# An attention and expert-bias layer on one core: the token-wise second half for two token tiles at a time, work moved from GpSimd to ScalarE, the last two heads in 32 bits

## The edit

The second half is done for both token tiles of a batch at once: three batches start at turns 28, 40 and 50, the small per-row operations have two columns instead of one, and the expert mix has turns of its own (38, 54, 60). GpSimd gives up the normalisation of the result and the high half of the normalised stream to ScalarE, and the shift of the attention's norm and the product under the mix's epsilon to VectorE; it keeps the deviations, the high half of the chosen weights, two small operations for the mix's shift, and the last addition. The transposing DMA of the stream moves from the fifth turn behind the start to the sixth, and carries both tiles. The preparation of the tokens of batches 2 and 3 and of the router is put a few turns earlier. In the last two units the probabilities, values, sums and output weights are float32, so a product is one float32 matmul and nothing is split; the last group's values are projected in turns 60 and 61 instead of 62. In the last batch the steps of both tiles are done step by step in pairs. Less central hunks are left out.

```diff
-FINISH_FROM = {0: 28, 1: 30, 2: 38, 3: 40, 4: 50, 5: 52}
-
-INSIDE = len(FINISH_FROM)
-
-TURN_MID, ROUTE, TURN_CHOSEN, MIX, STORE = 5, 6, 8, 10, 14
+
+FINISH_FROM = {0: 28, 1: 40, 2: 50}
+MIX_AT = {0: 38, 1: 54, 2: 60}
+
+TURN_MID, ROUTE, TURN_CHOSEN = 6, 6, 9
+
+STORE_AT = {44: 0, 60: 1}
 
 COPY_AT = {ORDER.index((b, HEADS - 1)) + 2: b for b in range(B - 1)}
 
...
+        def pair_stats(dve, who, b, sources):
+            bn6, mv, _, _ = pair_norm[who][lane_of(b)]
+            for i in range(2):
+                nc.vector.bn_stats(bn6[:, i, :], sources[i]).then_inc(stats_of[who], 1)
+            for i in range(2):
+                dve.wait_ge(stats_of[who], 2 * b + i + 1)
+                nc.vector.bn_aggr(mv[:, i, :], bn6[:, i, :]).then_inc(moments_of[who], 1)
+
...
+        def pair_deviations(pool, who, b, eps, scale):
+            _, _, var, rstd = pair_norm[who][lane_of(b)]
             pool.wait_ge(consts_ready, 2)
-            if who == "mix":
-                pool.wait_ge(mix_eps_ready, count)
-            pool.wait_ge(moments_of[who], count)
-            nc.gpsimd.tensor_scalar(var[:, :], mv[:, 1:2], eps, scale, ALU.add, ALU.mult).then_inc(var_of[who], 1)
-            pool.wait_ge(var_of[who], count)
+            pool.wait_ge(moments_of[who], 2 * (b + 1))
+            nc.gpsimd.tensor_scalar(var[:, :], pair_variances(who, b), eps, scale, ALU.add, ALU.mult).then_inc(
+                var_of[who], 1)
+            pool.wait_ge(var_of[who], b + 1)
             nc.gpsimd.tensor_tensor(rstd[:, :], var[:, :], minus_half[:, :], ALU.pow).then_inc(rstd_of[who], 1)
...
-                if step == "attn shift":
-                    _, mv, _, rstd = norm_of[f"attn{lane}"]
-                    pool.wait_ge(rstd_of["attn"], e + 1)
-                    nc.gpsimd.tensor_scalar(attn_shift[lane][:, :], mv[:, 0:1], rstd[:, 0:1], 1.0,
-                                            ALU.mult, ALU.mult).then_inc(attn_shift_ready, 1)
...
-                if step == "h high":
-                    pool.wait_ge(h_ready, e + 1)
-                    nc.gpsimd.tensor_copy(h_parts[lane][:, 0:D], h_sb[lane][:, :]).then_inc(h_high, 1)
...
                 if step == "mix rstd":
-                    inverse_deviation(pool, "mix", lane, mix_eps[lane][:, 0:1], 1.0, e + 1)
-                if step == "norm mix":
-                    _, mv, _, rstd = norm_of[f"mix{lane}"]
-                    pool.wait_ge(rstd_of["mix"], e + 1)
-                    pool.wait_ge(attn_shift_ready, e + 1)
-                    nc.gpsimd.tensor_scalar(mix_shift[:, :], mv[:, 0:1], rstd[:, 0:1], attn_shift[lane][:, 0:1],
-                                            ALU.mult, ALU.add).then_inc(mix_shift_ready, 1)
-                    pool.wait_ge(mix_shift_ready, e + 1)
-                    nc.gpsimd.tensor_scalar(y_n[lane][:, :], y_sb[lane][:, :], rstd[:, 0:1], mix_shift[:, 0:1],
-                                            ALU.mult, ALU.subtract).then_inc(y_normed, 1)
+                    _, _, var, rstd = pair_norm["mix"][lane]
+                    pool.wait_ge(mix_eps_ready, b + 1)
+                    pool.wait_ge(moments_of["mix"], 2 * (b + 1))
+                    nc.gpsimd.tensor_tensor(var[:, :], pair_variances("mix", b), mix_eps[lane][:, :],
+                                            ALU.add).then_inc(var_of["mix"], 1)
+                    pool.wait_ge(var_of["mix"], b + 1)
+                    nc.gpsimd.tensor_tensor(rstd[:, :], var[:, :], minus_half[:, :], ALU.pow).then_inc(
+                        rstd_of["mix"], 1)
+                if step == "mix shift":
+                    pool.wait_ge(rstd_of["mix"], b + 1)
+                    pool.wait_ge(attn_shift_ready, b + 1)
+                    nc.gpsimd.tensor_tensor(mix_mean[lane][:, :], pair_means("mix", b), pair_rstd("mix", b)[:, :],
+                                            ALU.mult).then_inc(mix_mean_scaled, 1)
+                    pool.wait_ge(mix_mean_scaled, b + 1)
+                    nc.gpsimd.tensor_tensor(mix_shift[lane][:, :], attn_shift[lane][:, :], mix_mean[lane][:, :],
+                                            ALU.subtract).then_inc(mix_shift_ready, 1)
                 if step == "output":
-                    pool.wait_ge(y_normed, e + 1)
-                    nc.gpsimd.tensor_tensor(out_sb[:, e, :], y_n[lane][:, :], x_mid[lane][:, :],
+                    pool.wait_ge(y_normed, 2 * (b + 1))
+                    nc.gpsimd.tensor_tensor(out_sb[:, 2 * b:2 * b + 2, :], y_n[lane][:, :, :], x_mid[lane][:, :, :],
                                             ALU.add).then_inc(out_ready, 1)
 
-            STEPS = {1: ("attn rstd", "attn shift"), 3: ("mid rstd",), 4: ("h high",), 7: ("mix eps", "chosen high"),
-                     11: ("mix rstd",), 12: ("norm mix",), 13: ("output",)}
+            STEPS = {1: ("attn rstd",), 3: ("mid rstd",), 8: ("chosen high",)}
+            MIX_STEPS = {2: ("mix rstd", "mix shift"), 5: ("output",)}
...
+            finish(2, "output")
+            finish(3, "attn rstd")
+            finish(3, "mid rstd")
+            finish(3, "mix rstd")
...
+                if step == "h high":
+                    act.wait_ge(h_ready, 2 * (b + 1))
+                    nc.scalar.activation(h_parts[lane][:, :, 0, :], h_sb[lane][:, :, :], ACT.Copy).then_inc(h_high, 1)
...
+                if step == "norm mix":
+                    act.wait_ge(mix_shift_ready, b + 1)
+                    act.wait_ge(y_ready, 2 * b + i + 1)
+                    nc.scalar.activation(y_n[lane][:, i, :], y_sb[lane][:, i, :], ACT.Identity,
+                                         bias=mix_shift[lane][:, i:i + 1],
+                                         scale=pair_rstd("mix", b)[:, i:i + 1]).then_inc(y_normed, 1)
+
+
+            STEPS_AT_START = {7: (("exponentials", 0),)}
+            STEPS_AT_END = {4: (("h high", 0),), 7: (("exponentials", 1),)}
+            MIX_STEPS_AT_END = {4: (("norm mix", 0), ("norm mix", 1))}
...
+            def copy_turned(U):
+                act.wait_ge(probs_turned, tensor_count(U))
+                nc.scalar.activation(last_pT[:, U % 2, :], pT_bank(U)[:, 0:PCOLS], ACT.Copy).then_inc(last_pT_copied, 1)
+
+            def copy_last_values():
+                act.wait_ge(v_projected, UNITS // 2)
+                nc.scalar.activation(last_v[:, :, :, :],
+                                     v_ps[1][:, :].rearrange("p (m h n) -> p m h n", m=2, h=2),
+                                     ACT.Copy, scale=QKV_DOWN).then_inc(last_v_copied, 1)
+
+            def copy_last_sum():
+                act.wait_ge(z_summed, UNITS)
+                nc.scalar.activation(last_z[:, 1, :], z_bank(UNITS - 1)[:, 0:SEQ], ACT.Copy,
+                                     scale=last_scale(UNITS - 1)).then_inc(last_sum_copied, 1)
...
             sums_high(UNITS - 3)
-            pT_high(UNITS - 1)
-            sums_high(UNITS - 2)
-            sums_high(UNITS - 1)
-            for step in ("copy mid", "exponentials", "copy chosen"):
-                for e in (6, 7):
-                    finish(e, step)
+            copy_turned(UNITS - 1)
+            copy_last_sum()
+            finish(2, "norm mix", 0)
+            finish(2, "norm mix", 1)
+            finish(3, "copy mid", 0)
+            finish(3, "copy mid", 1)
+            finish(3, "exponentials", 0)
+            finish(3, "exponentials", 1)
+            finish(3, "copy chosen")
...
+                if step == "attn shift":
+                    dve.wait_ge(rstd_of["attn"], b + 1)
+                    nc.vector.scalar_tensor_tensor(out=attn_shift[lane][:, :], in0=pair_means("attn", b), scalar=-1.0,
+                                                   in1=pair_rstd("attn", b)[:, :], op0=ALU.mult,
+                                                   op1=ALU.mult).then_inc(attn_shift_ready, 1)
...
+            STEPS_IN_MIDDLE = {5: (("h low", 0),), 7: (("strike", 0), ("strike", 1))}
+
+            STEPS_AT_END = {0: (("attn stats", 0),), 1: (("residual", 0), ("residual", 1)), 2: (("mid stats", 0),),
+                            3: (("norm mid", 0), ("norm mid", 1)), 4: (("attn shift", 0),),
+                            6: (("logits", 0), ("negate max", 0), ("top", 0), ("top", 1)),
+                            7: (("choose", 0), ("sum top", 0), ("mix eps", 0)), 8: (("chosen low", 0),)}
+            MIX_STEPS_AT_END = {0: (("mix", 0), ("mix", 1)), 1: (("mix stats", 0),)}
...
+            def copy_next_sum():
+                dve.wait_ge(z_summed, UNITS - 1)
+                nc.vector.tensor_scalar(last_z[:, 0, :], z_bank(UNITS - 2)[:, 0:SEQ], last_scale(UNITS - 2), None,
+                                        ALU.mult).then_inc(next_sum_copied, 1)
...
             sums_low(UNITS - 3)
-            pT_low(UNITS - 1)
-            finish(5, "mix stats")
-            finish(5, "mix moments")
-            sums_low(UNITS - 2)
-            sums_low(UNITS - 1)
...
+            copy_next_sum()
...
```

(146 more changed lines are left out.)

485 lines of the change are left out of this document (227 added, 258 removed).

## What the kernel has to compute

```python
h = layernorm(x)
q, k, v = (einsum('bsd,hed->bhse', h, W) for W in (W_Q, W_K, W_V))
scores = where(causal, -1e9, einsum('bhse,bhme->bhsm', q, k) / sqrt(128))
z = einsum('bhsm,bhme->bhse', softmax(scores), v)
x = x + layernorm(einsum('bhse,hde->bsd', z, W_O))

flat = layernorm(x).reshape(1024, 256)
p = softmax(flat @ router_weight.T + router_bias)
w, idx = top_k(p, 8)
y = flat * w.sum(-1, keepdims=True) + einsum('tk,tkh->th', w, expert_bias[idx])
out = x + layernorm(y.reshape(x.shape))
```

## Where the time went without the edit

| | before |
|---|---|
| median of the runs | 275.63 us |
| time of the profiled execution | 275.34 us |
| its span | 273.4 us |
| TensorE (PE) busy | 254.7 us, 93% |
| GpSimd (POOL) busy | 209.0 us, 76% |
| VectorE (DVE) busy | 198.4 us, 73% |
| ScalarE (ACT) busy | 166.4 us, 61% |
| granted TensorE clock, mean | 0.987 |
| chain that ended last, by engine | PE 55%, POOL 25%, issue 6%, DMA 5%, DVE 5% |

### Its profile

How to read it: one execution, slowest core, us unless ns; L and a number is a source line. 1 busy time by engine, 2 the same in 40 slices (tenths; PEclk the granted TensorE clock), 3 DMA queues, 4 the chain that set the end, 5 groups by cost and what they waited for, 6 DMA issues and landing times.

```text
span 273.4 us, 7131 instructions
## 1 busy us (share of the span) xinstructions
PE 254.7 (93%) x2454; PEld 224.4 (82%) x2454; DVE 198.4 (73%) x690; ACT 166.4 (61%) x481; POOL 209.0 (76%) x384
## 2 busy tenths in 40 slices
PE   7979999999999999999999999799999979999781
PEld 7757999989999999999988998589999758998670
DVE  3785877767768777777777776478866747877785
ACT  3786777767778766666666655256665535665330
POOL 4797777777789777867986779898669998777472
PEclk9999999999999999999999999799999999999997
DMA  7964588862332423253146423234434223534001
GB/s 221 413 196 60 128 218 202 200 136 58 60 61 55 54 50 50 59 61 60 29 83 81 62 59 41 60 76 84 60 64 55 54 50 77 84 65 60 19 22 38
DMA packets 58867, 24.35 MB, mean 89 GB/s; under 512 B 54480, under 2 KB 56784, under 8 KB 58832
## 3 DMA queue, kind: packets, MB, share of 16 engines
q1 hardware_dynamic: 58832, 23.90, 42.0%
HBM read 9.67 MB, written 1.05 MB: 39 GB/s over the span
## 4 chain that ended last, share of the span: by engine, by line
PE 55%; POOL 25%; issue 6%; DMA 5%; DVE 5%; SPq 1%; ACT 1%; POOLq 1%; DVEq 0%
PE qk_ps L1086 19%; PE o_ps L1140 10%; PE v_ps L1102 10%; POOL probs L500 6%; PE s_ps L1060 5%; PE z_ps L1121 5%; POOL expos L489 4%; POOL probs L498 3%; POOL expos L491 3%; DMA pT<-probs 3%; PE s_ps L1057 3%; PE z_ps L1125 2%; DMA w_raw<-in_weights_dram 2%; POOL y_n L462 2%; POOL w_lo L481 1%
## 5 line engine op out<-in xcount | busy, mean ns | idle before, releaser
L875 DVE SCALAR_TENSOR_TENSOR qk_lo<-qk_ps,qk_hi 128x512 f16<-128x512 f32 x63 | 43.6, 692 | 29.8 <-ACT qk_hi L617 29.8
L1086 PE MATMUL qk_ps<-xT_hi,w_hi 128*128 128x256 f16 x252 | 61.9, 273 | 0.3 <-DVE xT_lo L712 0.3
L1086 PE MATMUL qk_ps<-xT_lo,w_hi 128*128 128x256 f16 x252 | 61.8, 273 | 0.0
L500 POOL TENSOR_TENSOR probs<-expos,probs 128x384 f16<-128x384 f32 x62 | 57.0, 920 | 5.3
L489 POOL TENSOR_SCALAR expos<-expos,inv_sum 128x128 f32<-128x128 f32 x63 | 32.9, 522 | 33.5 <-DVE inv_sum L890 31.8
L603 ACT ACTIVATE expos<-neg_scores,neg_max 128x128 f32<-128x128 f32 x64 | 25.7, 402 | 44.1 <-DVE neg_max L857 43.7
L1086 PE MATMUL qk_ps<-xT_hi,w_lo 128*128 128x256 f16 x252 | 48.1, 273 | 0.0
L630 ACT ACTIVATE z_hi<-z_ps 128x256 f16<-128x256 f32 x63 | 24.2, 384 | 33.9 <-PE z_ps L1125 33.6
L617 ACT ACTIVATE qk_hi<-qk_ps 128x512 f16<-128x512 f32 x63 | 37.3, 592 | 7.6 <-PE qk_ps L1086 7.5
L1140 PE MATMUL o_ps<-w_hi,z_hi 128*128 128x256 f16 x128 | 35.1, 274 | 6.2 <-DVE z_lo L882 6.2
L882 DVE SCALAR_TENSOR_TENSOR z_lo<-z_ps,z_hi 128x256 f16<-128x256 f32 x63 | 26.4, 419 | 16.7 <-ACT z_hi L630 16.4
(11 more groups left out here) (177 smaller groups left out, 667.9 us busy)
## 6 DMA issues: line engine op xcount, KB each, us to landing
w_raw<-in_weights_dram SPq DMA_DIRECT2D x16, 512.0 KB, 4.8
out_dram<-out_sb SPq DMA_DIRECT2D x8, 128.0 KB, 1.8
pT<-probs SPq DMA_TRANSPOSE x62, 2.8
x_sb<-in_x_dram SPq DMA_DIRECT2D x3, 256.0 KB, 10.0
x_sb<-in_x_dram SPq DMA_DIRECT2D x2, 128.0 KB, 2.2
eb_sb<-in_expert_b_dram SPq DMA_DIRECT2D x2, 64.0 KB, 8.6
hT<-h_parts SPq DMA_TRANSPOSE x6, 2.5
partsT<-chosen_parts SPq DMA_TRANSPOSE x6, 2.4
```

Of the source, the lines that this page charges most:

```text
L500: nc.gpsimd.tensor_tensor(probs[:, s, PCOLS:2 * PCOLS], expos[:, s, :], probs[:, s, 0:PCOLS], ALU.subtract).then_inc(probs_split, 1)
L875: nc.vector.scalar_tensor_tensor(out=qk_lo[:, U % 2, :], in0=qk_bank(U)[:, :], scalar=QKV_DOWN, in1=qk_hi[:, U % 2, :], op0=ALU.mult, op1= ...
L1086: last = nc.tensor.matmul(qk_bank(U)[:, part * SEQ:(part + 1) * SEQ], w[i][:, h, base + c * P:base + (c + 1) * P], xT[j][:, c, b * SEQ:(b ...
```

## Timing with the edit

Faster: a run takes 2.5% less time than it did.

The changed kernel took 269.11 us, the median of four runs (268.51 to 269.37), beside 276.28 us of the kernel before in the same session: a ratio of 0.9746, 95% interval 0.9711 to 0.9782; the medians lie 7.2 us apart. The median lies in the predicted range, 0.9 us above the 268.2 us forecast. The profiled execution took 269.36 us with a span of 267.3 us, 6.1 us less than the span before; of its kernel's four runs it is among the slowest, while the profiled one of before (275.34 us) was as fast as that kernel's fastest.

A forecast was written before the change was run, and what follows sets the result against it. TensorE sets the pace up to 160 us, then probabilities held in GpSimd's queue delay it. Relieving that gains 6.3 us, the end net 1 us, in all 7.3 us: 268.2 us predicted, range 266.0 to 271.5 us.

The forecast's parts named there:

- GpSimd's queue held the probabilities: From 160 to 180 us, probabilities wait in GpSimd's queue behind second-half steps, among them the normalised result, 1.23 us a tile.
- ScalarE takes the normalisation without becoming the limit: Where TensorE fell behind, ScalarE, busy 8.39 to 12.22 of 20 us, has room for the normalisation moved from GpSimd.
- The middle: 160 to 180 and 220 to 240 us: TensorE regains idle time and lost clock, 6.5 us together, counted as 6.3.
- The end: Last units and output: 1.5 us gained up to the last sum, routing 0.5 us later behind it, net 1 us gained.
- 0.5 us for a float32 matmul of 256 columns: At the end, scaled from four 64-column matmuls at 0.56 us; saves little against three 16-bit matmuls.
- the last batch in pairs: Behind the last sum: pairs gain nothing, and the routing of both tiles starts together, 0.5 us later.
- The rival: Stream's later, doubled transposing DMA holds TensorE some 3 us in three batches; 278 us; slower by over 0.5%: 0.04.

## Looking back

### Why the prediction was right, and where its terms were off

**The main cause: GpSimd's queue held the probabilities, and the change took work out of it.** In the trace GpSimd's instructions follow each other in the order of its program. In the kernel before, three units' probabilities passed it from 160.46 to 177.80 us, between 9 us of the second half's steps; they started 5.0 us apart (3.9 us in the changed kernel), where TensorE takes 3.6 us a unit when nothing holds it. TensorE waited 4.6 us in all for the sums made from them; after the longest of these waits, 1.98 us, its granted clock lay at or near the lower of its two levels (1.2 of 2.4 GHz) for some 3.5 us, so that it was 0.91 over the stretch from 160 to 180 us; and the last unit's scores started 7.3 us later than with the work gone. The change brought GpSimd's second-half work from 12.2 to 4.6 us a batch, the long waits vanished, the clock in that stretch was 1.00, and the kernel took 0.9746 of the time. Five runs vary that load and bear it out. With the two moved steps alone the kernel took 0.9808 of the old time; with the pairs but these two steps left on GpSimd 0.9853 at their old price and 0.9782 at a lower one; with only one GpSimd instruction made 0.67 us shorter 0.9908; and with the new turns but 10.4 us of work a batch on GpSimd, part of it on a spare tile, 1.0016, nothing gained. So the new turns and the earlier preparation of the tokens show no gain of their own here, and the pairs count as far as they take work out of that queue.

**The step "ScalarE takes the normalisation without becoming the limit" held.** ScalarE was busy 12.92 of 20 us in that stretch afterwards, and paid 0.586 us a tile. The Trainium skill advises in "Perfetto Trace Analysis" (Optimizing GPSIMD Operations) to prefer other engines where possible. The runs agree as to the direction, but not that it always pays: with the two steps on GpSimd at their lower price, 1.9 us a batch, the last scores started at 244.5 us, and without them at 244.1 us, no more than executions of one kernel differ.

**The middle was under-counted, by 1.0 us.** The forecast added 2.62 us of idle time and 1.8 us of lost clock between 160 and 180 us and 2.06 us of idle time between 220 and 240 us, and took 6.3 us. Measured where the change of the end doesn't enter, with the 16-bit end put back, the last unit's scores started at 243.1 us instead of 250.4: 7.3 us. The forecast had read two stretches only; some smaller gaps lay outside (0.37 us of idle time between 200 and 220 us).

**The end was over-counted, by about 2 us; this is the mis-sized term.** The forecast had 1.5 us gained up to the last sum and 0.5 us lost behind it. The first is nothing: with the 16-bit end and the old place of the last values put back, the first statistics on the last sum started at 251.88 us, with the changed end at 251.96 us. The wait of 1.22 us ahead of the last projections did go, and from the last scores to the last sum it is 0.8 us less, but the values projected in turns 60 and 61 push those scores back by 1.0 us, for which the forecast names no price. Its 0.5 us for a float32 matmul of 256 columns came near (0.43 us measured), but by luck: the four records of 0.56 us that it scaled from are two matmuls with two records each, so its proportion would have given 1.1 us.

The second, the last batch in pairs, cost more than thought: 13.1 us from the last sum's statistics to the end of the last output, against 12.2 us tile by tile. The other runs repeat it: 13.0 to 13.5 us in the four others with pairs there, 12.2 us in the two others without. Each step now waits for both tiles: the statistics of the stream start 3.4 us behind the sum's statistics instead of 2.2 us. The routing of both tiles then starts together, 0.6 us later than the first tile's did before, about as forecast; what the forecast left out is the end, where the two outputs are written one behind the other, 0.88 us instead of 0.48 us. A small part, 0.15 us, is not the pairs but the queue again. The last batch's first deviation stood behind GpSimd's addition for batch 2, which had waited for ScalarE's normalisation, and started 0.32 us after its statistics were done (0.17 us in the run with the two steps back on GpSimd). The row of that addition:

```profile
252.10 1.27 POOL L500 TENSOR_TENSOR out_sb<-y_n,x_mid 128x512 f32<-128x512 f32 x1 [5.64 <-ACT y_n L614]
```

So the end lost 1.1 us in all (1.0 and 0.9 lost, 0.8 gained), where the forecast had 1.0 us gained.

**The total was right in part because the two errors cancel:** 7.3 us gained in the middle less 1.1 us lost at the end is 6.2 us, and the profiled spans differ by 6.1 us; the medians differ by 7.2 us. The forecast had 7.3 us.

**The rival did not come.** The forecast's way to a slower kernel was a wait for the stream's transposing DMA, which starts a turn later with both tiles, at some 3 us a batch. Between 20 and 243 us TensorE of the changed kernel waited once at the routing that this DMA feeds, for 0.2 us (the profile names no releaser), and 1.0 us in four waits for the probabilities' own DMA (1.3 us before).

**What stays open.** Load alone does not order all runs: the changed kernel with 10.4 us a batch was slower than the old one with 10.9 us. There three extra powers, 1.54 us, lie in a row ahead of a deviation; that such a clump costs more than the same work spread out was not tried by itself. Nor was the earlier preparation of the tokens and the router, which every run at the new turns has, nor the new middle with the old end tile by tile.

### What to carry to other kernels

An in-order engine that feeds the critical one is worth relieving only until its queue no longer delays the feed: two remedies that gained 1.5% and 1.9% alone gained 2.5% together (in the middle 5.0 and 5.2 us alone, 7.3 us together), so price them as alternatives, not as a sum. Read what the critical engine waits for, follow that back to the queue, and count everything in the queue ahead of the work, tiny operations included. Pairing two tiles is for work that hides behind something; where the work is itself the end of the kernel, single tiles overlap each other, and pairing makes the first wait for the second (0.9 us here).

### What the runs showed of the hardware that was not expected

- On GpSimd the same 128x256 scaling with two per-row operands took 1.218 to 1.227 us as multiply-then-subtract and 0.553 us as multiply-then-add. That form alone was worth 0.9% to this kernel (273.28 us beside 275.6 us). VectorE's nearest operation, a subtraction of one per-row operand on 128x256, took 0.342 us. The Trainium skill, in "GPSIMD Engine Reference" (Engine selection), says that one-input work on GpSimd runs at roughly line rate. With VectorE's time as the measure, the rows come some way towards that for the cheaper form, 1.6 times as long, and not for the dearer one, 3.6 times as long. Why the forms differ was not tried.
- On GpSimd a power on one column took 0.55 us and on two columns 0.71 us; an addition of 128x256 took 0.73 us and one of 128x512 1.26 us. Doing two tiles at once saved 0.39 us of 1.10 us for the power, and 0.20 us of 1.46 us for the addition.
- TensorE's four 32-bit matmuls of 256 columns for the last two heads took 1.89 us by the timeline (eight records, two for each, 0.38 us long and 0.22 us apart), so about 0.43 us each; three 16-bit ones took 0.33 us (0.66 us for six, by the chain). The 32-bit product saves the splitting, not TensorE's time.
